# QR pivot step: two-scalar multiplier, and the second pivot row in PSUM

## The edit

The multiplier column is computed by `tensor_scalar`, with the inverse pivot and the mask column as two per-partition scalars, in place of `scalar_tensor_tensor` with the mask as second tensor. The updated second pivot row is written to another part of PSUM bank 7, columns 256 to 383, and is read from there; the copy that it is computed from is still in SBUF (`row2`).

```diff
+        below_row = ps[0:R, 7, 2 * ROW2:3 * ROW2]
...
-                f = mark(v.scalar_tensor_tensor(out=fcol[:, k:k + 1], in0=X[:, k:k + 1], scalar=RD[:, k:k + 1],
-                                                in1=neg_below[:, k:k + 1], op0=ALU.mult, op1=ALU.mult))
+                f = mark(v.tensor_scalar(fcol[:, k:k + 1], X[:, k:k + 1], RD[:, k:k + 1], neg_below[:, k:k + 1],
+                                         ALU.mult, ALU.mult))
                 v.wait_ge(dve, u)
-                row = mark(v.scalar_tensor_tensor(out=row2[:, 1:n1], in0=r1[:, 1:n1], scalar=piv[:, 1:2],
+                row = mark(v.scalar_tensor_tensor(out=below_row[:, 1:n1], in0=r1[:, 1:n1], scalar=piv[:, 1:2],
                                                   in1=row2[:, 1:n1], op0=ALU.mult, op1=ALU.add))
...
-                invert(row2[:, 1:2], k + 1)
+                invert(below_row[:, 1:2], k + 1)
...
-                link(v.scalar_tensor_tensor(out=fcol[:, k + 1:k + 2], in0=X[:, k + 1:k + 2], scalar=RD[:, k + 1:k + 2],
-                                            in1=neg_below[:, k + 1:k + 2], op0=ALU.mult, op1=ALU.mult))
+                link(v.tensor_scalar(fcol[:, k + 1:k + 2], X[:, k + 1:k + 2], RD[:, k + 1:k + 2],
+                                     neg_below[:, k + 1:k + 2], ALU.mult, ALU.mult))
                 live = X[:, k + 2:k + 2 + n2]
-                return v.scalar_tensor_tensor(out=live, in0=row2[:, 2:2 + n2], scalar=fcol[:, k + 1:k + 2], in1=live,
+                return v.scalar_tensor_tensor(out=live, in0=below_row[:, 2:2 + n2], scalar=fcol[:, k + 1:k + 2], in1=live,
                                               op0=ALU.mult, op1=ALU.add)
```

## What the kernel has to compute

```python
def _L2_cond_ref(x, cond, P, W, b):
    U, _ = jnp.linalg.qr(P)
    R = _rotation(cond, W, b)                 # expm of a skew 64x64 matrix per sequence
    z = jnp.einsum('btn,nd->btd', x, U)
    z_rot = jnp.einsum('btd,bde->bte', z, R)
    x_rot = x + jnp.einsum('btd,nd->btn', z_rot - z, U)
    return x_rot
```

## Baseline

| | before |
|---|---|
| median of 3 runs | 552.11 us (551.70 to 552.41) |
| profiled execution, time | 553.72 us |
| profiled execution, span | 551.2 us |
| granted TensorE clock, mean | 0.808 |
| VectorE busy | 358.8 us (65%) |
| TensorE matmul busy | 395.3 us (72%) |
| GpSimd busy | 165.9 us (30%) |
| VectorE busy, 100 to 200 us | 92.9 of 100 us |
| GpSimd busy, 100 to 200 us | 48.8 of 100 us |
| chain that ended last | PE 46%, DVE 41%; largest DVE entries `fcol` L712 8%, `fcol` L727 5% |

### One profiled run, no edit

The page is one execution under the profiler, slowest core; times in us unless marked ns, Lnnn a source line. Parts: engine busy times, 40 slices in busy tenths (PEclk is TensorE's granted clock), DMA queues, the critical chain, the costliest instruction groups (busy, mean ns, idle before and its releaser), DMA issues.

```text
span 551.2 us, 8497 instructions
## 1 busy us (share of the span) xinstructions
PE 395.3 (72%) x3201; PEld 262.2 (48%) x3201; DVE 358.8 (65%) x1134; ACT 128.0 (23%) x222; POOL 165.9 (30%) x167
## 2 busy tenths in 40 slices
PE   4599976517273685455799889568688967797697
PEld 3355655415252574444344764335433844355337
DVE  6642458999999898974446785787666144566511
ACT  1021123000010111111133001686312111774230
POOL 3101684370826453510100522801200210332202
PEclk9995658667685887776599757769999966899899
DMA  9932200001010001010000020000000000000001
GB/s 220 201 87 70 48 0 2 7 5 12 1 12 1 11 7 12 7 18 7 0 0 1 2 74 9 0 1 3 1 0 1 1 1 0 1 2 3 1 0 43
DMA packets 24792, 11.98 MB, mean 22 GB/s; under 512 B 21632, under 2 KB 23152, under 8 KB 24672
## 3 DMA queue, kind: packets, MB, share of 16 engines
q1 hardware_dynamic: 24752, 11.45, 10.2%
HBM read 9.74 MB, written 1.70 MB: 21 GB/s over the span
## 4 chain that ended last, share of the span: by engine, by line
PE 46%; DVE 41%; issue 5%; ACT 4%; DMA 2%; POOL 2%; SPq 0%; DVEq 0%; POOLq 0%; ACTq 0%
PE ps L271 9%; PE ps L272 8%; DVE fcol L712 8%; PE ps L661 6%; DVE fcol L727 5%; PE ps L283 4%; PE ps L521 4%; PE ps L430 3%; DVE kexp L988 3%; PE ps L349 3%; PE ps L550 2%; DVE xn L852 2%; DVE rowmax L955 2%; PE ps L537 1%; PE ps L360 1%
## 5 line engine op out<-in xcount | busy, mean ns | idle before, releaser
L1291 POOL TENSOR_TENSOR x<-x,delta 128x144 f32<-128x144 f32 x48 | 23.6, 494 | 124.7 <-DVE delta L1012 65.8
L283 PE MATMUL ps<-W,const 64*64 64x66 f32 x128 | 17.8, 275 | 54.3 <-DVE W L730 53.3
L283 PEld LDWEIGHTS ps<-W,const 64*64 64x64 f32 x128 | 12.8, 171 | 66.8 <-DVE W L730 59.9
L271 PE MATMUL ps<-xmT,w 128*128 128x512 f32 (+1 forms) x60 | 35.4, 674 | 8.3 <-DVE xmT L867 8.3
L1316 POOL TENSOR_TENSOR kexp<-probs,qkv 128x2304 f32<-128x2304 f32 x4 | 24.4, 6101 | 47.2 <-ACT probs L1210 47.2
L661 PE MATMUL ps<-w,hT 128*128 128x144 f32 (+1 forms) x240 | 38.5, 325 | 0.0
L1354 POOL COPY vexp<-qkv 32x144 f32<-32x144 f32 x64 | 24.1, 377 | 43.9 <-ACT qkv L1161 40.2
L661 PEld LDWEIGHTS ps<-w,hT 128*128 128x128 f32 (+1 forms) x240 | 35.7, 219 | 1.6 <-issue 1.2
L1210 ACT ACTIVATE probs<-probs 128x512 f32<-128x512 f32 (+1 forms) x24 | 13.5, 561 | 96.8 <-DVE probs L959 86.7
L712 DVE SCALAR_TENSOR_TENSOR fcol<-W,RD,const 64x1 f32<-64x1 f32 x32 | 35.4, 1107 | 0.0
L1316 POOL TENSOR_TENSOR hT<-probs,qkv 128x2304 f32<-128x2304 f32 x4 | 24.4, 6092 | 35.3 <-ACT probs L1210 35.3
(11 more groups left out here) (174 smaller groups left out, 927.0 us busy)
## 6 DMA issues: line engine op xcount, KB each, us to landing
kexp<-rot_w_dram SPq DMA_DIRECT2D x1, 2560.0 KB, 20.3
w<-fc_w_dram SPq DMA_DIRECT2D x6, 360.0 KB, 21.6
hT<-ada_w_dram SPq DMA_DIRECT2D x3, 540.0 KB, 6.7
wq<-qkv_w_dram SPq DMA_DIRECT2D x3, 270.0 KB, 5.1
x<-x_in_dram SPq DMA_DIRECT2D x1, 576.0 KB, 3.7
o_scratch<-kexp SPq DMA_DIRECT2D x32, 18.0 KB
o<-o_scratch SPq DMA_DIRECT2D x8, 72.0 KB, 2.2
out_dram<-x SPq DMA_DIRECT2D x2, 288.0 KB, 2.1
```

Of the source, the lines that this page charges most:

```text
L271: pe.matmul(dst, lhs(0, k0), rhs(0, k0), start=True, stop=False)
L283: mm = pe.matmul(ps[0:R, 7, ROW2 * i:ROW2 * i + stop - k], ident[0:R, k + i:k + i + 1].to_broadcast([R, R]), src[:, k:stop], start=True, s ...
L1291: g.tensor_tensor(x[:, t, :], x[:, t, :], delta[:, t % 4, :], ALU.add).then_inc(done, 1)
```

## Expected

VectorE sets the order in block 0, and the chain of waits runs through its multipliers' 56 us excess. Waits given back, 29 us, less 2 us PSUM cost: 552 - 29 + 2 = 525 us, range 512 to 540.

## Measured

Faster: a run takes 4.9% less time than it did.

| | before | after |
|---|---|---|
| median | 551.90 us (550.50 to 552.41, 4 runs) | 524.52 us (521.36 to 527.62, 4 runs) |
| ratio, 95% interval | | 0.951 (0.945 to 0.957) |
| profiled execution, time and span | 553.72 us, 551.2 us | 525.09 us, 522.7 us |
| granted TensorE clock, mean | 0.808 | 0.830 |
| VectorE busy | 358.8 us | 331.9 us |

The account below looks back on a forecast made before the run.

Parts of the forecast that it names:

- The waits end where GpSimd passes from one product to the next: Block 0: long multipliers coincide with GpSimd's products; one starting at 163.9 is released 4.70 us later, at 168.6.
- Only about half of the 56 us of multiplier waits comes back: Block 0: 56 us of multiplier excess, 29 us forecast back; other VectorE operations with two SBUF inputs remain.
- The first wait: Block 0, first multiplier wait: forecast to give back about 1 us.
- each of the three attention steps with work on the matrix exponential: Block 0: two waits shrink to one ahead of the exponential work, about 3.3 us each, 10 together.
- the step near 162 us: Block 0, attention step beginning near 162 us: should give nearly all its 9.5 us of waits.
- the one with the switch from `W` to `M`: Block 0, attention step where elimination passes from W to M (L755): forecast to give almost nothing.
- two steps on `M`: Block 0, two attention steps during the elimination of M: forecast to give about 4.2 us each.
- The row in PSUM costs 30 ns in 64 steps, 2 us: Elimination in block 0: reading and writing the second row in PSUM may cost some 30 ns in 64 steps, 2 us.
- The gain is 29 us: Block 0: sum of the waits expected back over the attention steps, 29 us, before the 2 us PSUM cost.
- The strongest way to the other side: Multipliers: scalar form also reaches for the port, every wait stays, PSUM cost on top, about 554 us; chance of slower 0.06.
- the fifth step: Block 0, the attention step beginning near 162 us: its waits were forecast to give nearly all of 9.5 us.

## Looking back

### Why the prediction held in its sum, and which two terms were mis-sized

The main cause of the measured 27 us: a VectorE operation with two tensor inputs in SBUF waits for the running GpSimd product (5.4 or 6.1 us), and the change took this property from the operations of the elimination steps. In the kernel before, ten multiplier calls of 4.8 to 5.4 us and two of 4.4 us stand where others take 0.20. Four runs show it. With GpSimd's products cut to a ninth and VectorE's program untouched, the kernel before fell from 548.6 to 496.4 us. With the old multiplier operation kept but its mask in PSUM, beside the row in PSUM, and the products at full length, no multiplier waited, and the kernel took 514.8 us against 548.6. With the two-scalar multiplier alone, the wait moved to the next operation with two SBUF tensors, the update of the matrix with the second row (0.28 us to a mean of 1.27), and the kernel took 537.4 us. The second row in PSUM alone left every wait in place: 548.1 against 549.8 us, no difference that can be told. So the row does nothing that can be told by itself, the multiplier 11 us, and the two together 27.

The traces draw the line sharply. In the kernel before, 55 VectorE operations began well inside one of the full products (over 0.1 us after its start and 0.3 us before its end). All 13 with two tensors in SBUF waited for it, and none of the other 42 took over 5 ns more than its usual time. In the changed kernel all 9 of the first kind waited, and none of the 169 others, 31 two-scalar multipliers among them, took over 10 ns more than usual.

The Trainium skill, page "SBUF — State Buffer", section "Who interferes with whom", states the same rule: a VectorE instruction with two SBUF inputs contends with a GpSimd instruction that reads SBUF, as its second input comes through the shared read interface. The traces here agree; in the kernel before, a multiplier that started 0.06 us ahead of a product of 5.36 us was released with it:

```profile
75.65 5.44 DVE L712 SCALAR_TENSOR_TENSOR fcol<-W,RD,const 64x1 f32<-64x1 f32 x1
...
75.71 5.36 POOL L1330 TENSOR_TENSOR kexp<-qkv 128x2304 f32<-128x2304 f32 x1
```

Point by point (a chain step is one elimination step of two columns, an attention step the work of block 0 on one tile; `W` is the matrix of the first elimination, `M` of the second):

- *The waits end where GpSimd passes from one product to the next, as at 168.6 us.* Right but for a detail: at 168.55 us GpSimd began an addition of 0.49 us, and its next product only at 168.99.
- *Only about half of the 56 us of multiplier waits comes back, as other operations with two SBUF inputs will be reached while GpSimd works.* It held. After the change 27.6 us of waiting sit in the normalisation of the head sums (10.0), three operations of the matrix exponential (13.8) and the extraction of a diagonal between the eliminations (3.8); before, 4.4 us did.
- *The first wait gives 1 us, each of the three attention steps with work on the matrix exponential 3.3 us, the step near 162 us 9.5, the one with the switch from `W` to `M` nothing, two steps on `M` 4.2 each.* Measured with the change: 1.6 for the first, then 2.9, 3.1, 3.1, then 10.2, 0.6, 5.0 and 4.3. The order and the shape held. Each measured figure already contains the slower multiplier.
- *The row in PSUM costs 30 ns in 64 steps, 2 us.* This is the term that was wrong in kind: the row costs nothing (a chain step takes 1.58 us with row and mask in PSUM, 1.59 before). The cost lies where the prediction had none, in the two-scalar multiplier: 257 and 264 ns instead of 202 and 210, which makes a chain step 0.11 us longer. Over 64 steps that would be 7 us, and the kernel with the change is 7.5 us slower than the one that keeps the old operation with its mask in PSUM (0.952 against 0.938 of the kernel before). But the traces show only 2.2 to 2.7 us of it, in the 27 steps between 70 and 205 us; the rest was not located, and TensorE's clock differs too.
- *The gain is 29 us.* Too small: with the old multiplier operation and its mask in PSUM, where the step costs nothing more, it was 34 us. So the gain was put some 5 us too low and the cost some 5 us too low. The errors had opposite effects, and 525 us met the measured 524.5 partly by luck.
- *The strongest way to the other side: the scalar form waits as well; against it speaks that a two-scalar operation on 144 columns takes 351 ns, no sign of a double rate.* The multiplier did not wait: over its 64 calls on the first column of a pair the longest took 259 ns. But the reason given was a misreading. Between 144 and 512 columns the same form on SBUF goes from 348 to 534 ns, 0.51 ns a column, where the operation with two tensors goes from 424 ns at 256 columns to 691 at 512, 1.04 ns a column (one of its inputs in PSUM). The two-scalar form does run at the double rate there, and the 351 ns hid it behind a fixed part that the same two figures put at some 276 ns (an estimate). The wide form also shows what looks like the feared wait: in each of the eight traces exactly two of its 48 calls on 144 columns take 0.52 us instead of 0.35, and they start 0.06 us after a GpSimd addition of 0.49 us. From the kernel after (the four calls together take 1.31 us instead of 1.14 to 1.15, the first alone 0.52):

```profile
361.61 0.49 POOL L1292 TENSOR_TENSOR x<-x,delta 128x144 f32<-128x144 f32 x1
...
361.67 1.31 DVE L853 TENSOR_SCALAR xn<-x,mv,rstd 128x144 f32<-128x144 f32 x4 [0.75 <-POOL rstd L1298]
```

So the rival was dismissed for a reason that does not hold, and that it failed for an operation of one column was luck. Why one column escapes was not isolated.

Why the fifth step gained more than the two waits (9.5 us expected, 11.2 with the old operation and its mask in PSUM) was not isolated; TensorE's head sums lie in the same step and run at a clock that changes.

### What to carry to other kernels

Where short VectorE operations show durations of microseconds, look for a GpSimd instruction that ends when they do, and count the tensor inputs that each VectorE operation has in SBUF. Moving one operand to PSUM frees it, and costs nothing here; but free every such operation of the chain, or the wait goes to the next one (11 us of gain for the two-scalar multiplier alone, none that can be told for the row in PSUM alone, 27 for both). Before writing down the sum of the waits as the gain, list the operations behind them that have the same property: here they kept 28 of 60 us. For an operation on one column, a second tensor in PSUM was cheaper than a second per-partition scalar (197 against 256 ns). And a row at a single width says little about an operation's rate: compare two widths.

### What the runs showed of the hardware that was not expected

- `tensor_scalar` with two per-partition scalars takes 257 ns for one column, `scalar_tensor_tensor` with one scalar and two tensors 197 to 202 ns, and `tensor_scalar` with one scalar and one immediate, its tensor in PSUM, 206 ns. This points to some 50 ns for the second per-partition scalar, though no two of the three differ in that alone.
- A VectorE operation with two SBUF tensors that is already waiting for a GpSimd product gets in at the boundary to GpSimd's next instruction. (One that started only 0.06 us before the boundary, at 75.65 us in the kernel before, did not, and waited for the whole next product.) The one behind it then waits for all of that: in the kernel after, the head normalisation was let in after 0.73 us at 114.60, and the exponential's operation at 115.26 took 6.40 us instead of 1.22, of which GpSimd's next product had 5.44.
- The wait also runs the other way: in the kernel before, three GpSimd copies that usually take 0.31 us took 1.31 to 1.34 us when they started during a VectorE operation of 1.36 to 1.38 us with two SBUF inputs.
- The `tensor_scalar` on one SBUF column did not wait for GpSimd (64x1, at most 267 ns). The Trainium skill, page "SBUF — State Buffer", section "Who interferes with whom", says that `tensor_scalar` can take the shared ports when its operands meet the conditions of the two-port mode. The traces agree for a wider operand: 128x144 took 0.52 us instead of 0.35 in the two calls of each trace that started just behind a GpSimd addition. No run puts such a wide operation beside one of the long products.
- One dip of TensorE's granted clock, to 0.67 over a stretch of 9.8 us that took 6.8 us at 1.00 before, took back 3.0 us, a tenth of the gain, far from the code that was changed.
